# First layer's attention: unsplit keys and values in DRAM, dense products by pairs of query tiles, low probabilities ahead of low queries

**Profiler page.** The page is one execution under the profiler, slowest core; times in us unless marked ns, Lnnn a source line. Parts: engine busy times, 40 slices in busy tenths (PEclk is TensorE's granted clock), DMA queues, the critical chain, the costliest instruction groups (busy, mean ns, idle before and its releaser), DMA issues. The chain is left out here.

```text
span 3865.7 us, 65600 instructions
## 1 busy us (share of the span) xinstructions
PE 3422.4 (89%) x21360; PEld 2634.4 (68%) x21360; DVE 2453.4 (63%) x4610; ACT 1578.6 (41%) x2855; POOL 1106.9 (29%) x819
## 2 busy tenths in 40 slices
PE   6598998989869799999998669999859999699997
PEld 4477877777747588888886235555438888388883
DVE  4455555655532565666655578889468888388883
ACT  3344444544422444444443224666433333233332
POOL 1000000000013566666664320000013444444444
PEclk8799999999989899999999888999979999899998
DMA  4301000010010100000000232222034443134431
GB/s 144 133 3 45 3 23 24 3 46 1 1 34 0 48 17 18 18 18 18 18 16 0 76 122 80 82 80 83 30 104 115 114 114 97 35 107 114 114 97 48
DMA packets 146336, 216.75 MB, mean 56 GB/s; under 512 B 23824, under 2 KB 87184, under 8 KB 145936
## 3 DMA queue, kind: packets, MB, share of 16 engines
q1 hardware_dynamic: 140112, 207.33, 17.2%
q0 software_dynamic: 6144, 8.39, 1.3%
HBM read 170.45 MB, written 44.96 MB: 56 GB/s over the span
## 5 line engine op out<-in xcount | busy, mean ns | idle before, releaser
L1912 DVE TENSOR_REDUCE l2h_half<-l2h_s 128x1 f32<-128x512 f32 x512 | 337.5, 685 | 49.1 <-PE l2h_s L1814 48.1
L570 DVE TENSOR_REDUCE l0h_negtop<-l0h_sc 128x1 f32<-128x128 f32 (+7 forms) x256 | 192.9, 754 | 224.0 <-PE l0h_sc L485 221.4
L1899 ACT ACTIVATE l2h_PT<-l2h_s 128x1024 f32<-128x1024 f32 x256 | 248.3, 1022 | 163.9 <-PE l2h_s L1824 163.9
L642 ACT ACTIVATE l0h_PTH<-l0h_tp 128x512 fp32r<-128x512 f32 (+3 forms) x384 | 174.6, 488 | 254.8 <-PE l0h_tp L496 254.7
L559 POOL TENSOR_TENSOR l0h_wq_lo<-l0h_wq,l0h_wq_hi 128x256 fp32r<-128x256 f32 x16 | 11.8, 738 | 826.1 <-ACT l0h_wq_hi L628 826.1
L1814 PE MATMUL l2h_s<-l2h_K,l2h_Q 128*128 128x512 f32 x512 | 218.7, 466 | 23.3 <-DMA l2h_K<-l_split 20.8
L496 PE MATMUL l0h_tp<-ident,l0h_probs 128*128 128x128 f32 x1152 | 179.6, 279 | 63.0 <-DVE l0h_PTL L589 62.9
L652 ACT ACTIVATE l0h_probs<-l0h_sc,l0h_negtop 128x128 f32<-128x128 f32 (+7 forms) x256 | 190.3, 744 | 94.3 <-DVE l0h_negtop L570 93.4
L589 DVE TENSOR_TENSOR l0h_PTL<-l0h_tp,l0h_PTH 128x512 fp32r<-128x512 f32 (+3 forms) x384 | 200.8, 550 | 32.2 <-ACT l0h_PTH L642 29.2
L159 POOL TENSOR_TENSOR XN<-XN,n_rstd 128x512 f32<-128x512 f32 x32 | 39.8, 1266 | 594.2 <-DVE n_rstd L140 594.2
L511 PE MATMUL l0h_cx<-l0h_PTH,l0a_VH 128*128 128x256 f32 (+1 forms) x640 | 196.4, 307 | 0.0
(11 more groups left out here) (418 smaller groups left out, 9809.1 us busy)
## 6 DMA issues: line engine op xcount, KB each, us to landing
l3p_decb<-l_decays SPq DMA_DIRECT2D x128, 256.0 KB, 4.4
l3p_w<-L_w SPq DMA_DIRECT2D x34, 512.0 KB, 3.6
l2h_Q<-l_split SPq DMA_DIRECT2D x64, 256.0 KB
l2h_K<-l_split SPq DMA_DIRECT2D x64, 256.0 KB
l3p_prow<-l_decays SPq DMA_DIRECT2D x128, 128.0 KB, 3.1
l_split<-l2q_hi SPq DMA_DIRECT2D x16, 512.0 KB, 3.6
l_split<-l2q_lo SPq DMA_DIRECT2D x16, 512.0 KB, 3.8
l3p_wgu<-L_ffn_w_gate_up SPq DMA_DIRECT2D x32, 256.0 KB, 4.8
```

The lines of the kernel that those rows point to most:

```text
L570: dve.reduce_max(negtop[:, i % 4:i % 4 + 1], sc[s % 2][:, 0:(t + 1) * P], AX_X, negate=True).then_inc(top_ready, 1)
L642: act.activation(PTH[:, pair % 2, 4 * j:4 * j + m, i % 2 * P:(i % 2 + 1) * P], tp[n % 2][:, 0:m * P].rearrange("p (m n) -> p m n", m=m), A ...
L1899: act.activation(PT[:, b, kb, :], s2[kb % 2][:, :], ACT.Exp, scale=L2_SCALE).then_inc(exped, 1)
L1912: dve.reduce_max(half[:, b, t, z:z + 1], bank(slot_of(i))[:, :], AX_X).then_inc(s1_read, 1)
```

**Starting point.**

| what | value |
|---|---|
| time, median of 3 | 3868.26 us (3861.96 to 3872.4) |
| profiled execution | 3867.56 us, span 3865.7 us |
| TensorE (PE) busy | 3422.4 us, 89% |
| VectorE (DVE) busy | 2453.4 us, 63% |
| ScalarE (ACT) busy | 1578.6 us, 41% |
| GpSimd (POOL) busy | 1106.9 us, 29% |
| keys and values, 60 to 98 us | PE 38.00 us busy, DMA share 0.96, 274 GB/s |
| keys and values, 98 to 110 us | PE 0.94 us busy, DMA share 0.98, 349 GB/s |
| keys and values, 110 to 127 us | PE none, DMA share 0.97, 339 GB/s |
| heads, 450 to 650 us | PE 182.09, DVE 116.22, ACT 98.39, POOL 2.94 us busy, granted clock 0.97 |

**Computes.**

```python
q = jnp.einsum('bsh,he->bse', x, w_q).reshape(b, sq, GROUPS, HPG, KVC)   # 16 heads in 4 groups, 128 wide
kv = jnp.einsum('bsh,he->bse', x, w_kv)
k, v = jnp.split(kv, 2, axis=-1)
k = k.reshape(b, sk, GROUPS, KVC)
v = v.reshape(b, sk, GROUPS, KVC)
scores = jnp.einsum('bqgpd,bkgd->bgqpk', q, k) * (SCALE / LAYER_INDEX)
scores = jnp.where(causal[None, None, :, None, :], scores, -jnp.inf)
probs = jax.nn.softmax(scores, axis=-1).astype(x.dtype)
ctx = jnp.einsum('bgqpk,bkgd->bqgpd', probs, v).reshape(b, sq, HEADS * KVC)
return jnp.einsum('bse,eh->bsh', ctx, w_dense)
```

**Modification.** In `l0_kv` one copy of each key and value tile goes to DRAM, unsplit, by ScalarE and VectorE in turns; GpSimd splits a group's keys and values in SBUF after they are loaded, group 0 within `l0_kv`, the others during the heads. The staging ring has 8 buffers in place of 4. In the heads, the dense products of the two tiles of a pair are made together, one in each half of the `outp` bank, 4 slots behind the scores, and VectorE adds both under one wait. In a query slot VectorE makes the low probabilities of the unit two slots back first and the low queries after. The queries' high and low parts go by halves of 512 tokens, each as soon as its projection is made. Two reciprocals become one. The score, value and query products are the same.

```diff
-    kd = nc.dram_tensor("l0_k", [2, L0_GROUPS, P, T], F32, kind="Internal").ap()
-    vd = nc.dram_tensor("l0_v", [2, L0_GROUPS, P, TT, P], F32, kind="Internal").ap()
+    kd = nc.dram_tensor("l0_k", [L0_GROUPS, P, T], F32, kind="Internal").ap()
+    vd = nc.dram_tensor("l0_v", [L0_GROUPS, P, TT, P], F32, kind="Internal").ap()
...
         kv.k_loaded, kv.v_loaded = [st.sem(f"k_loaded{b}") for b in range(B)], [st.sem(f"v_loaded{b}") for b in range(B)]
...
-    for part, to in ((0, kv.KH), (1, kv.KL)):
-        sp.dma_start(to[:, tok].bitcast(F32), kd[part][ds(g, 1), :, tok].rearrange("a p n -> (a p) n")).then_inc(kv.k_loaded[b], 16)
+    sp.dma_start(kv.KL[:, tok].bitcast(F32), kd[ds(g, 1), :, tok].rearrange("a p n -> (a p) n")).then_inc(kv.k_loaded[b], 16)
...
+def split_keys(pool, kv, g, b):
+
+    tok = slice(b * S, (b + 1) * S)
+    pool.wait_ge(kv.k_loaded[b], 16 * g + 16)
+    pool.tensor_tensor(kv.KH[:, tok], kv.KL[:, tok].bitcast(F32), kv.zero[:, :], ALU.add).then_inc(kv.k_rounded[b], 1)
+    pool.wait_ge(kv.k_rounded[b], g + 1)
+    pool.tensor_tensor(kv.KL[:, tok], kv.KL[:, tok].bitcast(F32), kv.KH[:, tok].bitcast(F32), ALU.subtract).then_inc(kv.keys_here[b], L0_HPG)
+
+
+def split_values(pool, kv, g, b):
+    t = slice(b * NQ, (b + 1) * NQ)
+    pool.wait_ge(kv.v_loaded[b], 16 * g + 16)
+    pool.tensor_tensor(kv.VH[:, t, :], kv.VL[:, t, :].bitcast(F32), kv.zero[:, :].rearrange("p (t n) -> p t n", t=NQ), ALU.add).then_inc(kv.v_rounded[b], 1)
+    pool.wait_ge(kv.v_rounded[b], g + 1)
+    pool.tensor_tensor(kv.VL[:, t, :], kv.VL[:, t, :].bitcast(F32), kv.VH[:, t, :].bitcast(F32), ALU.subtract).then_inc(kv.values_here[b], L0_HPG)
...
 
     with Stage(nc, "l0kv") as st:
-        NB = 4
+        NB = 8
         acc = [st.ps(f"acc{i}") for i in range(8)]
...
-                        for i in range(NB):
-                            sp.wait_ge(stored[i], 32 * (FIRST // NB))
+                for c in range(DC):
+                    sp.dma_start(wkv[:, c, :], rows(a["L0_attn_w_kv"])[:, c, :]).then_inc(w_loaded, 16)
...
+                            sp.wait_ge(stored[m], 16 * (FIRST // NB + (m < FIRST % NB)))
                         for b in range(B):
                             load_keys(sp, kd, kv, 0, b)
                             load_values(sp, vd, kv, 0, b)
-                    sp.wait_ge(hi_ready, n + 1)
-                    sp.dma_start(target(n, 0), staged(hi, n)).then_inc(stored[n % NB], 16)
-                    sp.wait_ge(lo_ready, n + 1)
-                    sp.dma_start(target(n, 1), staged(lo, n)).then_inc(stored[n % NB], 16)
-                for i in range(NB):
-                    sp.wait_ge(stored[i], 32 * (len(jobs) // NB))
+                    kept(sp, n)
+                    if kind == "k":
+                        sp.dma_start(kd[i][:, j * BANK:(j + 1) * BANK], raw[:, n % NB, :]).then_inc(stored[n % NB], 16)
+                    else:
+                        sp.dma_start(vd.rearrange("g p t n -> p t g n")[:, i], raw[:, n % NB, :].rearrange("p (g n) -> p g n", g=L0_GROUPS)).then_inc(stored[n % NB], 16)
+                for m in range(NB):
+                    sp.wait_ge(stored[m], 16 * (len(jobs) // NB))
 
...
+                    act.wait_ge(w_loaded, 16 * DC)
                     act.activation(w_hi[:, c, :], wkv[:, c, :], ACT.Copy).then_inc(whi_ready, 1)
-                for n in range(len(jobs)):
+                for n in range(0, len(jobs), 2):
                     act.wait_ge(made, n + 1)
-                    wait(act, stored[n % NB], 32 * (n // NB))
-                    act.activation(hi[:, n % NB, :], acc[n % 8][:, :], ACT.Copy).then_inc(hi_ready, 1)
+                    wait(act, stored[n % NB], 16 * (n // NB))
+                    act.activation(raw[:, n % NB, :], acc[n % 8][:, :], ACT.Copy).then_inc(act_kept, 1)
...
                 for c in range(DC):
                     dve.wait_ge(whi_ready, c + 1)
                     dve.tensor_tensor(w_lo[:, c, :], wkv[:, c, :], w_hi[:, c, :].bitcast(F32), ALU.subtract).then_inc(wlo_ready, 1)
-                for n in range(len(jobs)):
-                    dve.wait_ge(hi_ready, n + 1)
-                    wait(dve, stored[n % NB], 32 * (n // NB))
-                    dve.tensor_tensor(lo[:, n % NB, :], acc[n % 8][:, :], hi[:, n % NB, :].bitcast(F32), ALU.subtract).then_inc(lo_ready, 1)
+                for n in range(1, len(jobs), 2):
+                    dve.wait_ge(made, n + 1)
+                    wait(dve, stored[n % NB], 16 * (n // NB))
+                    dve.tensor_copy(raw[:, n % NB, :], acc[n % 8][:, :]).then_inc(dve_kept, 1)
+
+            @block.gpsimd
+            def _(pool):
+                pool.wait_ge(zeroed, 1)
+                for b in range(B):
+                    split_keys(pool, kv, 0, b)
+                    split_values(pool, kv, 0, b)
 
...
-
-                for b in range(B):
-                    keys_arrived(0, b)
-                    values_arrived(0, b)
+                        for b in range(B):
+                            sp.wait_ge(scores_ready, NU * end + NQ * (b + 1))
+                            load_keys(sp, kd, kv, g + 1, b)
+                            sp.wait_ge(pv_done, NPAIR * end + NPAIR // B * (b + 1))
+                            load_values(sp, vd, kv, g + 1, b)
+
                 with sp.Fori(0, L0_GROUPS - 1) as g:
                     group(g, False)
...
                 def dense(h, i):
-                    if i == 0:
+
+                    pair = i // 2
+                    if pair == 0:
                         pe.wait_ge(wd_loaded, 16)
-                    pe.wait_ge(ctx_ready, NPAIR * h + i // 2 + 1)
-                    if i or not isinstance(h, int) or h > 0:
-                        pe.wait_ge(added, NU * h + i)
-                    pe.matmul(outp[:, 0:D], ctxT[:, i // 2 % 2, i % 2 * P:(i % 2 + 1) * P], wd[:, ds(h, 1), :].rearrange("p a n -> p (a n)"),
-                              start=True, stop=True).then_inc(dense_done, 1)
+                    pe.wait_ge(ctx_ready, NPAIR * h + pair + 1)
+                    if pair or not isinstance(h, int) or h > 0:
+                        pe.wait_ge(added, NPAIR * h + pair)
+                    for j in range(2):
+                        mm = pe.matmul(outp[:, j * D:(j + 1) * D], ctxT[:, pair % 2, j * P:(j + 1) * P],
+                                       wd[:, ds(h, 1), :].rearrange("p a n -> p (a n)"), start=True, stop=True)
+                    mm.then_inc(dense_done, 1)
...
                         turn_probs(*u)
-                    if u := unit_at(h, s, 5):
+                    if (u := unit_at(h, s, 4)) and u[1] % 2:
...
+
+                    for i in range(L0_HPG):
+                        h = L0_HPG * g + i
+                        if not last or i < L0_HPG - 1:
+                            split_weights(h + 1)
+                    if not last:
+                        for b in range(B):
+                            split_keys(pool, kv, g + 1, b)
+                            split_values(pool, kv, g + 1, b)
+
+                with pool.Fori(0, L0_GROUPS - 1) as g:
+                    group(g, False)
+                group(L0_GROUPS - 1, True)
 
...
                 def low_queries(n, b, bank):
-                    dve.wait_ge(qh_ready, n)
-                    q = slice(b * S, (b + 1) * S)
-                    dve.scalar_tensor_tensor(out=QL[:, q], in0=bank[:, :], scalar=L0_SCALE, in1=QH[:, q].bitcast(F32),
-                                             op0=ALU.mult, op1=ALU.subtract).then_inc(ql_ready, 1)
+                    for j in range(S // BANK):
+                        dve.wait_ge(qh_ready, 2 * n - 1 + j)
+                        q = slice(b * S + j * BANK, b * S + (j + 1) * BANK)
+                        op = dve.scalar_tensor_tensor(out=QL[:, q], in0=bank[:, j * BANK:(j + 1) * BANK], scalar=L0_SCALE, in1=QH[:, q].bitcast(F32),
+                                                      op0=ALU.mult, op1=ALU.subtract)
+                    op.then_inc(ql_ready, 1)
...
                 def invert(h, i):
+
                     dve.wait_ge(probs_ready, NU * h + i + 1)
-                    dve.reciprocal(inv[:, i % 8:i % 8 + 1], total[:, i % 8:i % 8 + 1]).then_inc(inverted, 1)
+                    dve.reciprocal(inv[:, i % 8 - 1:i % 8 + 1], total[:, i % 8 - 1:i % 8 + 1]).then_inc(inverted, 1)
...
                 def add_dense(h, i):
-                    b, t = UNITS[i]
-                    x = acc[:, b * NQ + t, :]
-                    dve.wait_ge(dense_done, NU * h + i + 1)
-                    dve.wait_ge(inverted, NU * h + i + 1)
-                    dve.scalar_tensor_tensor(out=x, in0=outp[:, 0:D], scalar=inv[:, i % 8:i % 8 + 1], in1=x, op0=ALU.mult, op1=ALU.add).then_inc(added, 1)
+                    dve.wait_ge(dense_done, NPAIR * h + i // 2 + 1)
+                    dve.wait_ge(inverted, NPAIR * h + i // 2 + 1)
+                    for j in range(2):
+                        b, t = UNITS[i - 1 + j]
```

(93 more changed lines are left out.)

**Estimate beforehand.** The prediction took TensorE to set the pace in the heads. From 3868 us it took 72 for waits in the heads, 16 for keys and values and 1 for handover, giving 3779 us, range 3753 to 3812.

**Effect.** The edit saved 2.7% of the run time.

The changed kernel takes 3760.68 us (median of 4, 3759.94 to 3762.1), the kernel before, in the same runs, 3865.11 us (3860.75 to 3872.4). The ratio is 0.9728, 95% interval 0.9711 to 0.9746: 104.4 us less.

A forecast was written before the change was run, and what follows sets the result against it.

The forecast's parts named there:

- The stall: Heads: TensorE stands 1.85 us per query slot until VectorE's low probabilities free a turning bank; 60.5 us over the stage.
- The waits for additions: Heads: dense products wait 19.1 us for the addition before them, mostly in the wake of the hold-up at the turning bank.
- The sum for the heads: Heads: of 79.6 us of TensorE's waits 72 us are gained; the rest are waits elsewhere or come back as small ones.
- the handover of later groups: Heads: later groups of keys and values are split with GpSimd nearly idle, ready before asked for; 1 us gained.
- TensorE's work is the same: Heads: the change leaves TensorE's work as it was; no gain counted for it.
- Keys and values: Stage before the heads: with halved traffic, GpSimd's group 0 split ends it near 111 us, 16 us earlier.
- their start, put at 91 us: Keys and values stage: GpSimd's eight passes for group 0 start near 91 us, the estimate for the first keys being back.
- The size of a pass: Keys and values stage: one GpSimd pass over 1024 columns takes 2.50 us, so eight take 20 us.
- Slower VectorE as the rival: Heads: GpSimd splits slow VectorE, waits return under other names, group 0's split ends later: 3885 us; chance of slower 0.02.
- The rest of the program is unchanged: Everything outside the keys and values stage and the heads: unchanged, no term in the sum.

**Why the prediction was right, and where its steps were not.**

- **Outcome.** Forecast were 3779 us and a gain of 89 us; measured are 3760.7 us and 104.4 us, inside the range of 3753 to 3812. The main cause of the gain is the order of VectorE's work in a query slot: low probabilities, which free a bank that TensorE waits for, ahead of low queries, whose bank is asked for again only two slots later. With that order alone put back the changed kernel took 3811.0 us, 50.3 us more. With the order alone in the kernel before, 3821.1 us, 46.3 us less. That the sum came so near is partly luck: one of its terms was too large, and others weren't in it.
- **The stall.** The prediction said that TensorE stood 1.85 us in each query slot, waiting for VectorE to free a bank of turned probabilities, and that this would go. That was right. With the order alone these waits fell from 62.9 to 4.7 us.
- **The waits for additions.** The prediction took the 19.1 us in which dense products waited for VectorE's additions mostly for the wake of the same stall. That step failed. With the order alone they rose to 51.3 us, as the stall had hidden them. It took the dense products in pairs to remove them: order and pairs together took 3789.8 us, 81.2 us less than before, 20.7 us more than the two gains alone sum to (46.3 and 14.2 us).
- **The sum for the heads.** 72 us and 1 us for the handover of later groups were forecast, 81.4 us came (928.3 to 846.9 us), but from other terms. Of the 82.0 us of these two waits 37.6 are left in the changed kernel (20.7 at the turned probabilities, 16.9 newly at the weighted values), so 44.4 us went, not 72. Other waits in the heads gave 3.4 us, among them the handover, 1.2 us before and none after. The remaining 33.6 us were not in the sum: TensorE was busy 839.5 us in the heads before and 805.8 us after, with the same products. With the order alone it was busy 817.6 us, 21.9 us less, and with order and pairs 805.8 us, another 11.8 us less. "TensorE's work is the same" held for the products and not for their time.
- **The clock.** It is most of those 21.9 us. After some of the 1.85 us stalls TensorE ran at half clock for about 3 us: 37.6 us of the 800 us of steady heads before (by chance the figure of the waits above), which at full speed would be 18.8 us, and none after. In time it cost less than that: the half heads with half clock (a half head is the stretch from one query slot to the next) took about 0.8 us more than the others. With 12 dummy products in most of each stall, and the order on VectorE as before, the half clock was gone and the kernel took 8.2 us less (ratio 0.998, 0.9971 to 0.999). The Trainium skill, "TensorE: Matmul & The Clock Gate", section "HAM oscillation — how this bites in real kernels", tells of a kernel whose recurring waits drop the clock again and again, so that the work behind each wait starts slow. This case's trace agrees, with 0.57 granted in the 4 us that begin about 1 us after such a stall, though the waits told of there are longer, about 3 to 5 us, and here the clock fell behind 13 of the 31 stalls and not behind each.
- **Halves of the queries.** The prediction gave them no price. With order and pairs and nothing else the heads took 853.7 us, with the whole change 846.9 us, so halves and the change to keys and values give 6.8 us there together. In the kernels with the pairs and the old order the same two steps give 23.1 us (916.3 and 893.2 us). The two figures differ by 16.3 us, and that is about what the order is worth less in the whole change (50.3 us lost by putting it back) than on top of the pairs alone (67.0 us gained). The halves alone were not run.
- **Keys and values.** 16 us were forecast from halved traffic with GpSimd's split of the first group as the new end; 13.9 us came. The mechanism is as told: GpSimd's eight passes of 2.34 to 2.39 us ran one right behind the other from 93.65 us, and the stage ended when they did, at 113.22 against 127.29 us. The term that was off is their start, put at 91 us. The split outlasted TensorE's last key product, which VectorE began to copy at 98.90 us. The size of a pass was nearly right, though the 2.50 us it was taken from were two operations of 512 columns. A pass of 1024 fp32 columns took 2.34 to 2.39 us there and 1.22 us on VectorE (the weights' low part). The Trainium skill, "GPSIMD Engine Reference", section "4.1 Engine selection", puts GpSimd at about half VectorE's speed for elementwise work with two inputs, and the trace agrees.
- **Slower VectorE as the rival.** The fear was that GpSimd's passes in the heads slow VectorE. With the change to keys and values alone, the two big waits in the heads were 62.9 and 20.2 us, against 62.9 and 19.1 before, and VectorE was busy 535.3 us both times.
- **Later layers: luck.** "The rest of the program is unchanged" held for the code. Yet 11.3 us of the 106.6 us between the two profiled spans lie in later layers. From the feed-forward's first product on, the eight profiles took between 2774.4 us (the whole change) and 2792.5 us (the change to keys and values alone), the kernel before 2785.2. The largest part goes with one race in the second layer's attention. There VectorE's 64 operations that make `l1a_shift`, on 128x4, take 0.16 us each, but some take 1.22 to 1.28 us: each of those begins 0.01 to 0.07 us after a GpSimd operation has begun and ends 0.01 to 0.02 us after that one's end. A long one and a short one, before the change:

```profile
1391.10 1.27 POOL L1161 TENSOR_TENSOR l1a_ks<-l1a_kswap,l1a_sink 128x512 f32<-128x512 f32 x1
1391.16 1.23 DVE L1201 SCALAR_TENSOR_TENSOR l1a_shift<-l1a_mv,l1a_rstd 128x4 f32<-128x4 f32 x1 [1.21 <-POOL l1a_rstd L1156]
...
1492.14 0.16 DVE L1201 SCALAR_TENSOR_TENSOR l1a_shift<-l1a_mv,l1a_rstd 128x4 f32<-128x4 f32 x1 [1.21 <-POOL l1a_rstd L1156]
1492.18 1.27 POOL L1161 TENSOR_TENSOR l1a_ks<-l1a_kswap,l1a_sink 128x512 f32<-128x512 f32 x1
```

Without a long one this attention took 805.4 us (the whole change) to 807.8 us, in four kernels; with 4, 5, 7 and 11 of them it took 812.5, 813.4 (before), 816.0 and 821.2 us (keys and values alone). So 8.0 us of the difference between before and after, and 7.8 us of what the change to keys and values alone lost again (6.5 us gained in the median, 14.5 us at the end of the heads), lie in that attention. The five long operations before the change added 5.5 us to VectorE's time there; the rest is in waits that go with them. No run was made to remove the race.

- **Still open.** Each kernel was profiled once, so it isn't shown whether the number of long operations belongs to a kernel or to one execution of it. Why TensorE is busy 11.8 us less with the dense products in pairs is not isolated either.

**What to carry to other kernels.**

When an engine that frees a buffer also has work that nobody waits for yet, put the freeing first; look for it where the bottleneck's wait repeats with the period of the loop. Before counting a second wait as the wake of the first, ask what would still hold it if the first were gone: here it grew from 19.1 to 51.3 us, and only both edits together gave 81.2 us. Price a short stall of TensorE with the clock behind it, read from the granted clock in windows of 1 or 2 us around it, and not from the idle time alone. Compare stages and not only spans: here 11.3 us of the gain came from code that nobody had touched.

**What the runs showed of the hardware that was not expected.**

- Stalls as short as 1.85 us were followed, after 13 of 31 and not after the others, by about 3 us at half clock; with the stall filled, never in the 800 us of steady heads. The length of the stall alone did not decide: stalls of 1.86 us, with the old order put back into the changed kernel, were followed by it 3 times in 31, and stalls of 2.22 us, with the pairs alone, 10 times in 31. A half head (from one query slot to the next) with half clock took about 0.8 us more before the change, and about 1.4 us more in the changed kernel with the old order put back.
- Dummy products can pay: 12 more products of 128x256 in each of 32 slots (1.69 us in the one shown) made the kernel 8.2 us faster.
- Busy times of groups of matmuls do not add up to TensorE's. The 512 dense products show 170.1 us before and 134.1 us after; at full clock they show 160.8 us one by one and 133.0 us in pairs, 27.8 us less, while TensorE as a whole was busy 11.8 us less.
- A VectorE operation on 128x4 that takes 0.16 us took 1.22 to 1.28 us, 27 times in four of the eight profiles, each time when a GpSimd operation of about 1.27 us had begun just before it.
